# Pieces of 2048 instead of 1024 columns for the FFN's weights, rounded in their staging buffer

## The chip, the cores and the metric

The kernel runs on all 8 cores of one Trainium2 chip. Each core computes one of the 8 batch entries and holds all weights; the cores do not talk to each other. The metric is the time on the device in microseconds (us) of the slowest core. A core has the engines TensorE (PE; PEld is its weight load), VectorE (DVE), ScalarE (ACT), GpSimd (POOL) and SyncE (SP). Here SyncE issues nearly all DMAs, in order, and waits in its own queue for what a DMA needs.

## The reference, cut to what matters

```
x = x + layernorm(ssm(layernorm(x)))        # x: 4096 tokens x 1024, per core
x = x + layernorm(ffn(layernorm(x)))

ssm:  u = x W_in;  s = silu(x W_sel_in);  a, b, c, d = split(s W_sel_out)
      h[t] = sigmoid(a) h[t-1] + tanh(b) u;  y = (tanh(c) h + d_param sigmoid(d) u) W_out

weight_quant(w): m = clip(mean(|w|), 1e-5);  clip(round(w / m), -1, 1) * m
act_quant(x):    s = 127 / clip(max(|x|) per token, 1e-5);  clip(round(x s), -128, 127) / s

ffn:  h = act_quant(x) weight_quant(w1)     # w1: 4096 x 1024
      h = silu(depthwise_conv3(h) + b)      # over the tokens
      y = act_quant(h) weight_quant(w2)     # w2: 1024 x 4096
```

The quantised weights are -1, 0 or 1, kept as 8-bit floats (w1q, w2q, 32 KB of each partition's memory apiece). Each FFN matrix is read twice: once for the mean of its magnitudes, which must be complete, and once for the rounding.

## The kernel before, in words

The program has two parts, one after the other, each written out by loops that append instructions to one list for each engine; the order in the lists is the order of issue, and semaphores carry the dependences.

**The SSM part** is `half_step(H)`, H = 0 to 35: one group of 128 tokens enters in each half-step, and several groups are under way at once. Odd half-steps have the u and selection products of a pair of groups (`usel_mm`, L302 and L310), even ones the gates (`gates_mm`, L328). VectorE runs the recurrence (`recur`, L350 to L363), the statistics of the output product (`out_mm` L374, `out_stats` L382 and L384) and the residual add (`out_res`, L395); the next output product waits for that add. ScalarE normalises (xn, L280), evaluates Silu (selh, L321), and Tanh (bcg, L340, and ad, L344). x tiles are loaded two half-steps ahead into a ring of 11, and the result x2 is stored to memory.

**The FFN part** is a loop over n: 8 token blocks (f) times 32 channel tiles. For each n there is a first product of 8 matmuls (`w1_mm`, L728), its evacuation on ScalarE (`evac`, L734), a convolution in three operations (tap on ScalarE L753, L770, L776 and L781 on VectorE), Silu (L788), extremes (L796), and from n = 46 on the second product (`w2_mm`, L877) of the tiles of one block before. The first products wait for all of w1q and for the last bcg and ad.

**The weight work** is a third thread, the generator `weight_work`. It goes through a list of steps, one at each call of `next(work, None)`; these calls stand in both parts. A step is of one of four kinds: (0, p) sums the magnitudes of piece p of w1, (2, p) those of w2, (1, p) rounds a piece of w1, (3, p) one of w2. The sum is one ScalarE instruction (`abs_sum`, L557) with a read-out of its accumulator. A rounding (`rounded`) is two: multiply by 1/mean and add a large constant, so that the fraction falls away, from the staging buffer to one of two buffers kw (ScalarE in the SSM part, L543; GpSimd in the FFN part, L540), then take the sign, to w1q or w2q (always ScalarE, L547). The sign of a step is issued at the next step (the list `late`). The means are formed by VectorE and a matmul of ones (`mean_begin`, L513; `mean_end`, L520 to L524), in the half-step that follows the last sum.

Pieces have D = 1024 columns, 0.5 MB. Staging buffers: 8 of pool s, which lie in the memory of w2q, 7 of stgQ in that of w1q, 3 and later 4 of pool c. 14 pieces of w1 (`KEEP`) stay where they are between sum and rounding, the other 18 are read again. `issue(k + 12)` appends the loads of the steps up to 12 ahead as far as the pool has a free buffer; the DMA waits for the operation that freed it.

## Time and profile before

| | us |
|---|---|
| median of 3 runs (lowest, highest) | 1293.35 (1292.61, 1295.97) |
| profiled execution | 1298.81 |
| its span, slowest core (core 1) | 1297.2 |
| spans of the 8 cores | 1288.8 to 1297.2 |
| TensorE busy in the span | 1145.6 (88%) |
| VectorE busy | 1069.1 (82%) |
| ScalarE busy | 912.2 (70%) |
| GpSimd busy | 413.1 (32%) |

The share of busy time is an average over stages with different bounds. The SSM part runs until about 316 us, where the first L728 matmul starts; the first product of the second FFN matrix starts at 467.4 us; the last matmul ends some 8 us before the end. The times in the trace count from the first instruction of core 1, and all rows are of that core.

### The profile page before, as it was taken

The numbers are of one execution on the slowest core, as the hardware profiler recorded it, in microseconds if no ns is written. First come the engines' busy times: TensorE is split into PE (matmuls) and PEld (weight loads), VectorE is DVE, ScalarE is ACT, GpSimd is POOL, SyncE is SP. The second block draws the span as 40 slices with busy tenths as digits, with TensorE's granted clock in tenths as the row PEclk, the third lists the DMA queues.
The fourth block names the chain that finished last, engine by engine and source line by source line (L and its number), as shares of the span: only waits on it lengthen the run. The fifth ranks groups of instructions, "written<-read, shape, count | busy, mean of one in ns | idle before, by whom it ended". The sixth has DMA issues, their size and how long they took to land.

```text
span 1297.2 us, 17964 instructions; the slowest of 8 cores (1288.8 to 1297.2 us)
## 1 busy us (share of the span) xinstructions
PE 1145.6 (88%) x5896; PEld 583.9 (45%) x5896; DVE 1069.1 (82%) x2187; ACT 912.2 (70%) x1217; POOL 413.1 (32%) x647
## 2 busy tenths in 40 slices
PE   0378799988665789999999999999999999999997
PEld 0256667765222334444444444444444444444443
DVE  0268889986998899999989998998999899878761
ACT  0798989998798787677767767777776776666101
POOL 1124222221774113334433334433333442212232
PEclk9987878888899899999999999999999999999899
DMA  9997579994763112221222211121221111000122
GB/s 204 317 327 228 173 243 308 317 312 160 248 188 113 39 25 79 56 61 58 71 77 61 78 58 57 57 90 58 77 62 57 57 58 58 33 34 33 65 66 81
DMA packets 69867, 153.79 MB, mean 119 GB/s; under 512 B 34448, under 2 KB 34448, under 8 KB 69520
## 3 DMA queue, kind: packets, MB, share of 16 engines
q1 hardware_dynamic: 69344, 150.03, 37.2%
q0 software_dynamic: 432, 2.62, 1.2%
q8 instruction: 48, 0.79, 0.2%
q14 instruction: 43, 0.35, 0.1%
HBM read 114.36 MB, written 33.55 MB: 114 GB/s over the span
## 4 chain that ended last, share of the span: by engine, by line
PE 67%; DVE 14%; ACT 8%; DMA 4%; issue 3%; SPq 2%; POOL 1%; DVEq 0%; POOLq 0%; ACTq 0%
PE pF L877 32%; PE pO L728 27%; DMA stg<-w1T 4%; PE pF L328 3%; SPq L73 2%; PE pO L374 2%; DVE h L776 2%; DVE h L781 1%; DVE xs L395 1%; DVE hsc L358 1%; ACT w2q L547 1%; ACT h L788 1%; POOL kw L540 1%; ACT kw L543 1%; ACT hp L734 1%
## 5 line engine op out<-in xcount | busy, mean ns | idle before, releaser
L877 PE MATMUL pF<-w2q,h 128*128 128x512 fp8e4 x1984 | 465.5, 380 | 0.7 <-DVE h L856 0.7
L728 PE MATMUL pO<-xqT,w1q 128*128 128x512 bf16 x1792 | 426.9, 382 | 13.6 <-ACT hp L734 8.6
L877 PEld LDWEIGHTS pF<-w2q,h 128*128 128x128 bf16 x1984 | 194.2, 98 | 233.3 <-issue 4.3
L728 PEld LDWEIGHTS pO<-xqT,w1q 128*128 128x128 fp8e4 x1792 | 175.4, 98 | 229.8 <-issue 23.4
L734 ACT ACTIVATE hp<-pO 128x512 bf16<-128x512 f32 x224 | 133.3, 595 | 158.6 <-PE pO L728 158.6
L776 DVE SCALAR_TENSOR_TENSOR h<-hp,cwt,h 128x512 bf16<-128x512 bf16 x256 | 198.0, 774 | 36.3 <-ACT h L766 35.7
L753 ACT ACTIVATE bt<-hp,cwt 128x512 bf16<-128x512 bf16 x256 | 183.9, 718 | 7.0
L788 ACT ACTIVATE h<-h 128x1024 bf16<-128x1024 bf16 x128 | 134.6, 1051 | 60.1 <-DVE h L781 59.5
L849 DVE TENSOR_TENSOR h<-h,bc 128x512 bf16<-128x512 bf16 x256 | 143.9, 562 | 0.0
L781 DVE TENSOR_TENSOR h<-h,bt 128x512 bf16<-128x512 bf16 x256 | 131.2, 512 | 15.0 <-ACT bt L753 1.7
L908 POOL TENSOR_SCALAR sm<-sm 128x1 f32<-128x1 f32 x32 | 16.7, 521 | 357.4 <-DVE sm L900 357.4
L728 PE MATMUL pF<-xqT,w1q 128*128 128x512 bf16 x256 | 67.1, 414 | 33.0 <-ACT hp L734 29.2
L766 ACT ACTIVATE h<-hp,cbt,cwt 128x512 bf16<-128x512 bf16 x114 | 91.2, 800 | 0.0
L796 DVE TENSOR_TENSOR accP<-accP,h 128x1024 bf16<-128x1024 bf16 x120 | 86.3, 719 | 0.1
L918 ACT ACTIVATE yev<-pF,sm 128x1024 f32<-128x1024 f32 x31 | 37.2, 1201 | 67.8 <-POOL sm L913 67.8
L796 DVE TENSOR_TENSOR accN<-accN,h 128x1024 bf16<-128x1024 bf16 x120 | 84.4, 704 | 0.0
L921 POOL TENSOR_TENSOR yev<-yev,x2r 128x1024 f32<-128x1024 f32 x31 | 73.1, 2358 | 30.7 <-ACT yev L918 30.7
L328 PE MATMUL pF<-selh,wsoT_b 128*128 128x256 bf16 x512 | 73.5, 314 | 4.3 <-ACT selh L321 4.3
L748 POOL COPY hs<-hp 128x8 bf16<-128x8 bf16 x64 | 16.8, 263 | 175.3 <-ACT hp L734 175.3
L856 DVE TENSOR_SCALAR h<-h 128x512 bf16<-128x512 bf16 x248 | 71.0, 286 | 1.2
L287 PE MATMUL pT<-identb,xn 128*128 128x128 bf16 x256 | 24.6, 253 | 53.1 <-ACT xn L280 52.0
L310 PE MATMUL pF<-xinT,wselT_b 128*128 128x256 bf16 x512 | 66.5, 295 | 0.0
(149 smaller groups left out, 1527.6 us busy)
## 6 DMA issues: line engine op xcount, KB each, us to landing
stg<-w1T SPq DMA_DIRECT2D x40, 512.0 KB, 10.7
xs<-x SPq DMA_DIRECT2D x32, 512.0 KB, 8.3
stg<-w2T SPq DMA_DIRECT2D x32, 512.0 KB, 7.5
x2c<-xs SPq DMA_DIRECT2D x32, 512.0 KB, 8.5
stgC<-w2T SPq DMA_DIRECT2D x32, 512.0 KB, 5.2
x2r<-x2c SPq DMA_DIRECT2D x31, 512.0 KB
out<-yev SPq DMA_DIRECT2D x30, 512.0 KB, 2.9
x2q<-x2c SPq DMA_DIRECT2D x28, 512.0 KB, 3.7
```

The costliest lines, as they stand in the source:

```text
L328: t = P(lambda e, gi_=gi_, m=m, k=k: e.matmul(pF[:, at + 256 * gi_:at + 256 * (gi_ + 1)], wsoT[:, 1024 * k + 128 * m:1024 * k + 128 * (m + ...
L728: p_w1[n] = P(lambda e, k=k: e.matmul(bankW1(n), w1q[:, HD * k + 128 * c:HD * k + 128 * (c + 1)], xT[:, :, k, :], start=(k == 0), stop=(k ...
L734: a_ev[n] = A(lambda e: e.activation(hp3[:, n % 8, 2:514], bankW1(n), AF.Identity), *((v_stt[n - 8], a_bt[n - 8], g_sv[n // 4 - 2]) if n > ...
L753: a_bt[n] = A(lambda e: e.activation(bt[n % 3][:, :], hp3[:, n % 8, 1:513], AF.Identity, scale=cwt[:, 3 * c + 1:3 * c + 2]), v_cv[n - 3] i ...
L766: v_ts[n] = A(lambda e: e.activation(H_, hp3[:, n % 8, 0:512], AF.Identity, bias=cbt[:, c:c + 1], scale=cwt[:, 3 * c:3 * c + 1]), free, g_ ...
L776: v_stt[n] = V(lambda e: e.scalar_tensor_tensor(H_, hp3[:, n % 8, 2:514], cwt[:, 3 * c + 2:3 * c + 3], H_, OP.mult, OP.add), v_ts[n])
L781: v_cv[n] = V(lambda e: e.tensor_tensor(H_, H_, bt[n % 3][:, :], OP.add), v_stt[n], a_bt[n])
L788: a_si[n] = a_si[n - 1] = A(lambda e: e.activation(pair(n), pair(n), AF.Silu), v_cv[n])
L796: t = V(lambda e: e.tensor_tensor(acc[:, :], acc[:, :], pair(n), o), mm_tok[which], a_si[n])
L849: q_tok[m] = V(lambda e: e.tensor_tensor(piece(m), piece(m), bc2[f % 2][:, 128 * g:128 * (g + 1)].unsqueeze(1).to_broadcast([128, 4, 128]) ...
L877: p_w2[m] = P(lambda e, c=c, jj=jj, hid=hid: e.matmul(pb[:, 512 * jj:512 * (jj + 1)], hid, w2q[:, D * c + 512 * jj:D * c + 512 * (jj + 1)] ...
L921: g_fo[Gx] = G(lambda e: e.tensor_tensor(Y[:, :], Y[:, :], X2[:, 0:D], OP.add), *x2_ld[Gx], a_fa[Gx])
```

## The change

Pieces have DP = 2048 columns (1 MB), 16 to a matrix (NP). The rounding is done in place, in the staging buffer, so the buffers kw are gone and a staging buffer is free only after the sign, no longer after the rounding. There are 4 buffers in pool s, 3 in stgQ, 2 and later 3 in pool c; together they have the bytes of before. 7 pieces of w1 are kept. `issue` looks 6 steps ahead. The steps are half as many, and so the calls: in a half-step with H < 8 two instead of four, later one, and a second in each fourth (before: two, and a third in each second); in the FFN part one for each second n. The waste output of the sum is in 8-bit floats (junk8).

```diff
-    kw = [sb("kw%d" % k, D, F32) for k in range(2)]
-    stgC = [sb("stgC%d" % k, D, F32) for k in range(4)]
+    stgC = [sb("stgC%d" % k, DP, F32) for k in range(3)]
...
-    kqA = [stgC[3], sb("kqA1", D, F32)]
+    kqA = [stgC[2][:, D:DP], sb("kqA1", D, F32)]
+    junk8 = nc.alloc_sbuf_tensor_at("junk8", [128, DP], F8, offset=place[0])
...
-        KEEP = list(range(25, 32)) + [22, 23, 24] + list(range(18, 22))
-        r_order = list(range(31, 17, -1)) + list(range(18))
-        steps = [(0, p) for p in list(range(18)) + KEEP] + [(2, p) for p in range(3)]
-        for i in range(32):
+        KEEP = [13, 14, 15, 11, 12, 9, 10]
+        r_order = list(range(15, 8, -1)) + list(range(9))
+        steps = [(0, p) for p in list(range(9)) + KEEP] + [(2, p) for p in range(2)]
+        for i in range(NP):
             steps.append((1, r_order[i]))
-            if i + 3 < 32:
-                steps.append((2, i + 3))
-        steps += [(3, p) for p in range(32)]
+            if i + 2 < NP:
+                steps.append((2, i + 2))
+        steps += [(3, p) for p in range(NP)]
...
-                t = A(lambda e: e.activation(kf[:, :], src[:, :], AF.Identity, bias=rcc, scale=scale),
-                      kw_free[r], buf[3], v_mean[0], v_mean.get(1))
+                t = A(lambda e: e.activation(src[:, :], src[:, :], AF.Identity, bias=rcc, scale=scale),
+                      buf[3], v_mean[0], v_mean.get(1))
             def sign():
-                kw_free[r] = A(lambda e: e.activation(dst, kf[:, :], AF.Sign, bias=nrc,
-                                                      saturate=False), t, *toks)
-                put(kw_free[r])
+                put(A(lambda e: e.activation(dst, src[:, :], AF.Sign, bias=nrc, saturate=False),
+                      t, *toks))
...
-                issue(k + 12)
+                while late:
+                    late.pop(0)()
+                issue(k + 6)
                 assert issued[0] > k
                 at = source(k)
-                while late:
-                    late.pop(0)()
...
-                    release(buf, at, t)
+                    def put1(t, p=p, buf=buf, at=at):
+                        v_w1q[p] = t
+                        if at == "q":
+                            q_read[p] = t
+                        release(buf, at, t)
...
-            next(work, None)
...
-            if H < 8:
+            if H < 8 or H % 4 == 3:
                 next(work, None)
...
-            if H < 8 or H % 2:
-                next(work, None)
...
-            next(work, None)
+            if n % 2 == 0:
+                next(work, None)
```

Three places in the order of issue matter below.

TensorE at the end of the SSM part, before: gates (L328) of the last pair but one, an output product, then the mean of w2 (L520, from wsum), and the last u and selection products behind it.

```order
L374 MATMUL pO<-woutT_b,ysb_92 128x512 x4
L287 MATMUL pT<-identb,xn_81 128x128 x8
L328 MATMUL pF<-selh,wsoT_b 128x256 x32
L374 MATMUL pO<-woutT_b,ysb_92 128x512 x4
L520 MATMUL pT<-wsum,ones 128x1
L302 MATMUL pT<-xinT_62,winT_b 128x256 x16
L310 MATMUL pF<-xinT_62,wselT_b 128x256 x32
```

And now:

```order
L376 MATMUL pO<-woutT_b,ysb_89 128x512 x4
L289 MATMUL pT<-identb,xn_78 128x128 x8
L522 MATMUL pT<-wsum,ones 128x1
L330 MATMUL pF<-selh,wsoT_b 128x256 x32
L376 MATMUL pO<-woutT_b,ysb_89 128x512 x4
L304 MATMUL pT<-xinT_62,winT_b 128x256 x16
L312 MATMUL pF<-xinT_62,wselT_b 128x256 x32
```

The matmul of the mean has moved ahead of the gates, one half-step up.

ScalarE from the last selh to the first evacuation, before:

```order
L321 ACTIVATE selh<-pF 128x1024
L547 ACTIVATE w1q<-kw_64,consts 128x1024
L543 ACTIVATE kw_63<-stgC_68,consts,wcons 128x1024
L547 ACTIVATE w2q<-kw_63,consts 128x1024
L543 ACTIVATE kw_64<-stgC_67,consts,wcons 128x1024
L340 ACTIVATE bcg<-pF 128x1024
L547 ACTIVATE w2q<-kw_64,consts 128x1024
L543 ACTIVATE kw_63<-stgC_66,consts,wcons 128x1024
L344 ACTIVATE ad<-pF 128x1024
L547 ACTIVATE w2q<-kw_63,consts 128x1024
L543 ACTIVATE kw_64<-stgC_65,consts,wcons 128x1024
L547 ACTIVATE w2q<-kw_64,consts 128x1024
```

And now, up to the evacuation (L734):

```order
L323 ACTIVATE selh<-pF 128x1024
L547 ACTIVATE w1q<-stg_97,consts 128x2048
L543 ACTIVATE stgC_65<-stgC_65,consts,wcons 128x2048
L342 ACTIVATE bcg<-pF 128x1024
L346 ACTIVATE ad<-pF 128x1024
L547 ACTIVATE w2q<-stgC_65,consts 128x2048
L543 ACTIVATE stgC_64<-stgC_64,consts,wcons 128x2048
L547 ACTIVATE w2q<-stgC_64,consts 128x2048
L543 ACTIVATE stgC_63<-stgC_63,consts,wcons 128x2048
L734 ACTIVATE hp<-pF 128x512
```

Ahead of ad there stood three signs and three roundings of 1024 columns behind selh; now it is one of each, of 2048.

SyncE in the last third of the SSM part, before (stg are the weight buffers, xs the x tiles in, x2c the tiles out):

```order
L73 DMA stg_97<-w2T 128x1024
L73 DMA stg_98<-w1T 128x1024
L73 DMA xs_71<-x 128x1024
L73 DMA x2c<-xs_73 128x1024
L73 DMA stg_102<-w2T 128x1024
L73 DMA stg_101<-w1T 128x1024
L73 DMA stg_103<-w2T 128x1024
L73 DMA xs_72<-x 128x1024
L73 DMA x2c<-xs_74 128x1024
```

And now:

```order
L75 DMA stg_96<-w1T 128x2048
L75 DMA xs_67<-x 128x1024
L75 DMA x2c<-xs_69 128x1024
L75 DMA stg_94<-w2T 128x2048
L75 DMA xs_68<-x 128x1024
L75 DMA x2c<-xs_70 128x1024
L75 DMA stg_95<-w1T 128x2048
L75 DMA stg_97<-w2T 128x2048
```

One load of 1 MB stands where two or three of 0.5 MB stood, and two in each fourth half-step.

## Rows read from the trace of the kernel before

**Rows 1.** The page's first line.

```profile
span 1297.2 us, 17964 instructions; the slowest of 8 cores (1288.8 to 1297.2 us)
```

**Rows 2.** Windows by stage: engines' busy us (x count), PEclk, DMA share, GB/s.

```profile
33.00:97.00 64.00, 36.15 (x275) 27.93 (x276) 30.35 (x53) 53.35 (x83) 10.25 (x29) 0.90 1.00 322
...
180.00:285.00 105.00, 97.05 (x733) 74.04 (x732) 96.82 (x170) 96.19 (x114) 28.91 (x85) 0.81 0.94 302
285.00:316.00 31.00, 24.27 (x173) 17.98 (x170) 20.47 (x36) 26.44 (x29) 3.94 (x9) 0.86 0.46 155
...
345.00:410.00 65.00, 42.53 (x168) 15.58 (x168) 62.58 (x97) 58.67 (x79) 48.88 (x39) 0.95 0.59 177
...
467.00:1290.00 823.00, 816.44 (x3808) 372.57 (x3808) 707.23 (x1535) 533.68 (x733) 264.84 (x357) 1.00 0.20 60
```

**Rows 3.** Groups by line: form, count | busy us, mean ns | idle before.

```profile
L557 ACT ACTIVATE junk<-stg 128x1024 bf16<-128x1024 f32 x54 | 56.6, 1049 | 10.2 <-DMA stg<-w1T 8.6
...
L918 ACT ACTIVATE yev<-pF,sm 128x1024 f32<-128x1024 f32 x31 | 37.2, 1201 | 67.8 <-POOL sm L913 67.8
L547 ACT ACTIVATE w1q<-kw,consts 128x1024 fp8e4<-128x1024 f32 x32 | 36.6, 1143 | 0.2
...
L437 ACT ACTIVATE x2q<-x2q,consts,sm 128x1024 f32<-128x1024 f32 x28 | 34.5, 1233 | 1.2 <-DVE sm L434 0.6
...
L543 ACT ACTIVATE kw<-stg,consts,wcons 128x1024 f32<-128x1024 f32 x22 | 27.1, 1231 | 0.8 <-DVE wcons L524 0.8
...
L935 ACT ACTIVATE yev<-pF,sm 128x512 f32<-128x512 f32 x2 | 1.4, 774 | 12.6 <-POOL sm L913 12.6
```

**Rows 4.** Waits, 180 to 285 us: total us, times, longest.

```profile
PE pO L374 <- DVE xs L395: 7.9, 7, 1.1
ACT bcg L340 <- PE pF L328: 4.8, 7, 0.7
```

**Rows 5.** ScalarE in time: start, us, operation, [idle before <-releaser].

```profile
234.69 1.02 ACT L340 ACTIVATE bcg<-pF 128x1024 bf16<-128x1024 f32 x1 [0.61 <-PE pF L328]
...
306.51 1.02 ACT L321 ACTIVATE selh<-pF 128x1024 bf16<-128x1024 f32 x1 [1.05 <-PE pF L310]
...
314.99 1.00 ACT L344 ACTIVATE ad<-pF 128x1024 f32<-128x1024 f32 x1
...
323.71 0.60 ACT L734 ACTIVATE hp<-pF 128x512 bf16<-128x512 f32 x1 [0.92 <-PE pF L728]
```

**Rows 6.** TensorE in order of time, at the seam.

```profile
299.34 3.32 PE L302 MATMUL pT<-xinT,winT_b 128*128 128x256 bf16 x16 [1.61 <-DVE wcons L522]
...
307.68 3.65 PE L328 MATMUL pF<-selh,wsoT_b 128*128 128x256 bf16 x32 [0.34 <-ACT selh L321]
...
316.14 7.03 PE L728 MATMUL pF<-xqT,w1q 128*128 128x512 bf16 x24 [3.77 <-ACT ad L344]
323.00 1.03 PE L374 MATMUL pO<-woutT_b,ysb 128*128 128x512 bf16 x4
```

**Rows 7.** VectorE in order of time, at the seam.

```profile
312.40 0.70 DVE L382 BATCH_NORM_STATS2 sm<-pO 128x6 f32<-128x512 f32 x1 [1.21 <-PE pO L374]
...
316.03 0.43 DVE L350 TENSOR_SCALAR ad<-ad 128x512 f32<-128x512 f32 x1 [2.08 <-ACT ad L344]
...
324.14 0.70 DVE L382 BATCH_NORM_STATS2 sm<-pO 128x6 f32<-128x512 f32 x1 [2.34 <-PE pO L374]
```

**Rows 8.** DMA issues, 240 to 270 us, with median us to landing.

```profile
stg<-w1T SPq DMA_DIRECT2D x5, 512.0 KB, 9.9
```

**Rows 9.** VectorE where the mean of w1 is formed.

```profile
98.97 0.19 DVE L513 TENSOR_REDUCE wsum<-wsum 128x1 f32<-128x32 f32 x1 [2.98 <-ACT junk L557]
```

**Rows 10.** GpSimd's roundings, line L540: duration ns min/median/max.

```profile
L540 POOL TENSOR_SCALAR kw<-stgC,wcons,consts x26: 1189/1872/3129, 327.8 to 405.7; 128x1024 f32<-128x1024 f32 x26
```

**Rows 11.** VectorE in order of time, beside GpSimd's roundings.

```profile
396.85 1.53 DVE L796 TENSOR_TENSOR accP<-accP,h 128x1024 bf16<-128x1024 bf16 x1
...
398.96 0.68 DVE L796 TENSOR_TENSOR accN<-accN,h 128x1024 bf16<-128x1024 bf16 x1
```

More of the change, by code:

```diff
@@ L26 @@
 NH4 = 72
+DP = 2048
+NP = 16
 LAG = 6
@@ L151, in build_program @@
     place[0] = w2q_at
-    stg = [sb("stg%d" % k, D, F32) for k in range(8)]
+    stg = [sb("stg%d" % k, DP, F32) for k in range(4)]
     assert place[0] <= w2q_at + 32 * D
     place[0] = w1q_at
-    stgQ = [sb("stgQ%d" % k, D, F32) for k in range(7)]
+    stgQ = [sb("stgQ%d" % k, DP, F32) for k in range(3)]
     place[0] = both_end
@@ L464, in build_program @@
         v_w1q, v_w2q, v_mean, v_part = Z(34), Z(34), {}, []
[L468 to L471 removed]
+        KEEP = [13, 14, 15, 11, 12, 9, 10]
+        r_order = list(range(15, 8, -1)) + list(range(9))
+        steps = [(0, p) for p in list(range(9)) + KEEP] + [(2, p) for p in range(2)]
+        for i in range(NP):
             steps.append((1, r_order[i]))
[L473 to L477 removed]
+            if i + 2 < NP:
+                steps.append((2, i + 2))
+        steps += [(3, p) for p in range(NP)]
+        pool = {"s": deque((stg[k], "wp%d" % k, None) for k in range(4)),
+                "c": deque((stgC[k], "wc%d" % k, None) for k in range(2))}
         staged, issued = {}, [0]
[L479 removed]
+        s_last = [None] * 4
         def source(k):
             h, p = steps[k]
[L484 to L485 removed]
+            return None if h == 1 and p in KEEP else "q" if h == 0 and p >= 13 else (
+                "c" if h == 3 or h == 0 and p >= 11 else "s")
         def issue(upto):
@@ L990, in build_program @@
         g_z[0] = G(lambda e: e.memset(hs4[:, 1, :, :], 0.0))
-        q.wait("t", a_bc[NB - 1], a_ad[NB - 1], *v_w1q[0:32])
+        q.wait("t", a_bc[NB - 1], a_ad[NB - 1], *v_w1q[0:NP])
         w1_mm(0)
@@ L1075, in build_program @@
                     hold_scale()
-            next(work, None)
+            if n % 2 == 0:
+                next(work, None)
             if n == 31:
-                q.wait("v", v_w2q[31], *kw_free, *d_x2[NG - 5:NG])
+                q.wait("v", v_w2q[31], *d_x2[NG - 5:NG])
                 q.wait("a", *d_x2[NG - 5:NG])
```

48 lines of the change are left out of this document (20 added, 28 removed).

## The prediction

> **What bounds the kernel now.** I read the page's first lines first [rows 1]: the profiled execution spans 1297.2 us (1298.81 us with what lies around it), against a median of 1293.35 us of the three timed runs. So sums below are differences against this trace, and I take them off the median unchanged. Then the busy time by stage [rows 2]. From 467 us on, TensorE is busy 816.4 of 823 us: the two FFN products set the pace there, the change touches none of their instructions, and this stage only moves as a block with the moment at which it starts. Everything is therefore decided before 467 us. Four stages lie there:
> - 33 to 97 us: DMA share 1.00 at 322 GB/s, TensorE 36.2, VectorE 30.4, ScalarE 53.4 of 64 us. Memory traffic is the bound.
> - 180 to 285 us (steady SSM stage): TensorE 97.1, VectorE 96.8, ScalarE 96.2 of 105 us. The waits say which closes the loop [rows 4]: TensorE waits for VectorE's residual add (L395) seven times in 105 us, once in two half-steps, so two half-steps take 15.0 us. ScalarE itself waits for TensorE's gates seven times (4.8 us): once in each period it has caught up. ScalarE is not in the loop.
> - 285 to 316 us, and on to 345: the seam between the two programs. TensorE is busy 24.3 and VectorE 20.5 of 31 us; it is a chain from engine to engine.
> - 345 to 410 us: VectorE 62.6 and ScalarE 58.7 of 65 us, with GpSimd rounding w2.
>
> **The change, cost by cost.** *ScalarE's fixed cost.* The same function with 512 and 1024 columns takes 774 and 1201 ns [rows 3], so 0.834 ns per column. A piece of 2048 columns then takes about 1049 + 854 = 1903 ns for the sum of magnitudes (two of 1024: 2098), 1231 + 854 = 2085 for the rounding (2462), 1143 + 854 = 1997 for the sign (2286). In place costs nothing extra: L437 works in place with the same form and takes 1233 ns [rows 3]. Successive instructions overlap by about 0.1 us, so a pair saves about 0.1 to 0.2, 0.3 and 0.2 us. Over 32, 19 and 32 pairs that is some 17 us of ScalarE's time. In the steady stage ScalarE is not in the loop, so this buys nothing there, if its order does no harm. Worst case by hand: between selh and bcg ScalarE now issues one rounding, one sign and one sum of magnitudes of 1024 columns (3.4 us by their rows, 3.3 with the overlap and the read-out of the sum) and then idles 0.61 us [rows 3, 5]: 3.9 us of room. Afterwards at most a sign and magnitudes of 2048 columns stand there, 3.8 us. A half-step with two calls can overrun this by about 0.4 us (an estimate: two calls are 5.8 us); xn, which stands behind bcg, is taken by TensorE only behind an output product, so this is covered too. I book 0; bounds 0 and 0.4 us in each of some 12 periods, +5 us.
>
> *Start.* Bytes ahead of the last piece of w1 are the same (ten x tiles, w_out, 16 MB of w1), and the DMA engines never pause [rows 2], so it lands at the same time. But its magnitudes now take 0.9 us more behind the landing, VectorE already waits 2.98 us for them [rows 9], and selh and so the gates move behind them: 0.4 to 0.8 us late. I book +0.6.
>
> *The seam, first part.* The mean of w2 is now asked for one half-step earlier, ahead of gates(14) instead of ahead of the last u product (the TensorE rows of the section on the change). There TensorE waited 1.61 us for VectorE's wcons [rows 6]. VectorE then takes wcons while TensorE runs gates. The u and selection products (299.34 to 306.5) start 1.6 us earlier; selh, at 306.51 [rows 5], is at about 304.8.
>
> *The seam, second part.* From selh to the last tanh (ad) ScalarE had three roundings and three signs of 1024 columns and bcg ahead of it: selh 306.51, ad 314.99 [rows 5]. Now it has one sign, one rounding, bcg: 304.8 + 0.95 + 1.9 + 2.0 + 0.9 = 310.5, about the time at which the gates (305.7 + 3.65 [rows 6]) are done. VectorE waited 2.08 us for ad at 316.03, and TensorE's first FFN product too, at 316.14 after 3.77 us [rows 6, 7]. What is late next is VectorE's own work ahead of the recurrence: the statistics of out_mm(29), now at 312.40, which moves with the products to about 310.5 and takes some 1.6 us until the recurrence can start, so the recurrence starts at about 312.1 (3.9 us earlier); the FFN product starts at about 311.4 (4.7 us earlier). Its three tiles, 6.9 us, lie ahead of the next output product, 323.00 [rows 6], which gates VectorE's wait at 324.14 [rows 7]: 318.4 instead, 4.6 us earlier. ScalarE's first evacuation, 323.71 [rows 5], has two signs and two roundings of 2048 columns between ad and itself, 7.8 us: 319.2, 4.5 us earlier. All three paths give 3.9 to 4.7 us. Term: -4.6 us; bounds -1.6 (only the first part) and -6.
>
> *The w2 rounding beside the first FFN products.* 26 GpSimd roundings of 1024 columns become 13 of 2048. Alone one takes 1.19 us, in the median 1.87 [rows 10]. VectorE's accP at 396.85 takes 1.53 us where accN at 398.96 takes 0.68 [rows 11]: about 0.8 us is spent blocked, once per rounding. Twice the data in half as many instructions blocks the same sum, 1.6 us at a time. VectorE is 96% busy in this stage, so ScalarE's saving of 0.2 us per pair (2.6 us in all) mostly falls into its waits. The longer pieces make both engines' turns coarser. I book 0; bounds -3 and +5 us (0.4 us per piece).
>
> The Trainium skill (SBUF — State Buffer, Who interferes with whom) says that GpSimd and VectorE take this pair as an exclusive lock for a whole instruction. That would make each block as long as the instruction that holds it; the trace agrees in that the blocked time is a constant 0.8 us. By this rule the sum is the one I used.
>
> *Stores and queues.* The weight loads on SyncE fall from 114 to 57 instructions by the lists of steps, each of twice the size; the x loads and x2c stores between them keep their places. A buffer is now free after the sign, which is issued one step later, not after the rounding. SyncE waits in order, so the x load behind it waits too, up to 2 us more; it is used two half-steps (15 us) later and lands in about 11 us: covered.
>
> For the first tiles behind the seam VectorE is still free in part and ScalarE is not; two pairs of signs of 0.2 us each count there, -0.4 us.
>
> Sum: +0.6 - 4.6 - 0.4 = -4.4 us, so 1293.35 - 4.4 = about 1289.0 us.
>
> **Rivals.** *A. The gain is given back beside w2's rounding.* For it: VectorE has nothing to spare there, and a block of 1.6 us makes ScalarE's Silu wait, which already waits for VectorE. Against: total blocked time is unchanged. 0.35 us in each of 13 pieces is 4.5 us: 1293.5 us.
>
> *B. More than forecast.* ScalarE's wait and saving both turn into time at 345 to 410 us (-2.6), and the start shortens. For the second the trace has little: pieces of 0.5 MB already run at 322 GB/s with no pause [rows 2]. A rate 3% higher would shorten the 64 us by 2 us. Together: about 1284.5 us.
> The Trainium skill (DMA: Bandwidth & Descriptors, Bandwidth) asks for transfers of at least 1 MiB to reach three quarters of the peak, which speaks for B's second half; the trace, in which the queue is never empty, speaks against it, and a gain would need more than 322 GB/s in the stage from 33 to 97 us.
>
> *C. Slower: loads come late in the steady stage.* There were eight buffers of 0.5 MB, now there are four of 1 MB. A load is issued three steps ahead of its use; there are five steps in four half-steps (30 us), so that is 18 us on average and 15 us at the tightest, minus 2 us for the sign that frees the buffer: 13 us. A 0.5 MB piece lands in 9.9 us there [rows 8] with the DMA at 0.94 of its time [rows 2]; one of 1 MB needs its extra 0.5 MB at 302 GB/s, 1.7 us: 11.6 us. That leaves 1.4 us. If landing instead grows with the size (19.8 us), three steps take about 22 us instead of 18, 1.3 us more in each of the 14 steps that still load: +18 us, 1307 us. It decides from a landing time of about 14 us on; from there each microsecond costs about 4 us in all.
>
> *D. The seam is bound by something else.* If VectorE's chain of statistics and x2 stores, not ad, sets the end, only the first part stays: -1.6 + 0.6, 1292.3 us.
>
> **How the numbers follow.** Forecast as worked out 0.47 (own range 1287 to 1291); A 0.14; B 0.14; C 0.12 (1295 to 1307); D 0.13. Around 1289.0 the bound for a measurable change (0.3%, 3.9 us) lies at 1289.5, so about six tenths of the forecast count as faster: 0.28 + 0.14 (B) + a remainder of 0.04 where A or D come only in part = 0.46. Within 0.3%: 0.19 + most of A and D, 0.35. Slower: C, and 0.07 for costs at the bounds (ScalarE late in each period, +5), 0.19. The range of 8 in 10 runs from 1282 (B with the seam's bound) to 1300 (C in part).
>
> **What would show it.** Right: the steady period stays 15.0 us and the first L728 product starts near 312 us instead of 316.14; TensorE no longer waits 1.61 us for wcons; the stage from 467 us is as long as before and starts 4 to 5 us earlier. Wrong: ScalarE waits for DMA stg<-w1T or stg<-w2T between 200 and 290 us (C); the stretch from the first L728 product to the start of the stage in which TensorE is full, 316 to 467 us now, grows by more than 2 us (A); the DMA rate at 33 to 97 us rises above 322 GB/s (B); ad is early but the evacuation is not (D).

## The result, and the profile after

| | before | after |
|---|---|---|
| median of 5 runs (lowest, highest), us | 1293.35 (1292.61, 1297.93) | 1286.42 (1285.50, 1288.52) |
| ratio of the times, 95% interval | | 0.9938 (0.9922 to 0.9955) |
| profiled execution, us | 1298.81 | 1287.95 |
| span of its slowest core, us | 1297.2 (core 1) | 1286.3 (core 5) |

The kernel is 0.6% faster, some 7 to 8 us where 4.4 were forecast. (A few executions of most kernels here were disturbed and are left out of the comparisons.)

The slowest core is another one in each profile, so stages are compared as means over the eight cores. The marks are the first matmul of the mean of w1, the residual add of group 27, the first L728 product, the first evacuation L734, the first L877 product, the last one and the end. The left column is a moment, the others are the time from one mark to the next, worked out from the starts in the trace. Every experiment of the next section has its row.

```
us                mean w1  to add 27  to L728  to L734  to L877  to last L877  to end    span
before               98.4      201.9     11.1      7.6    143.9         820.1     8.9  1292.1
after                95.7      196.9      7.3      9.2    145.0         819.8     9.1  1283.0
after_again          95.5      197.4      7.5      9.2    145.1         819.6     8.9  1283.1
packets_4k           97.7      197.7      7.5      9.6    144.1         820.7     9.1  1286.4
scalar_halves        98.5      199.6      7.4      9.5    147.7         820.4     9.0  1292.2
pool_halves          95.2      196.7      7.3      9.2    143.6         821.0     9.1  1282.1
fill8                95.1      193.9      7.3      9.2    145.1         819.4     8.9  1278.9
odd_calls            96.5      195.9      7.3      9.2    143.8         821.0     8.9  1282.6
mean_late            96.2      196.4      7.9      8.7    145.6         819.8     8.9  1283.4
seam_less            95.3      196.4      7.5      9.2    145.2         819.8     9.1  1282.4
before_fill8_copy    98.5      196.6     10.8      7.6    143.8         819.8     8.9  1286.0
all_halves_copy     100.0      200.4      7.8      9.7    143.9         820.6     9.3  1291.6
best1_copy           95.8      197.4      7.3      9.2    143.0         820.4     9.1  1282.2
fill8_copy           95.4      194.3      7.5      9.2    145.0         819.6     8.9  1279.9
```

The changed kernel gains 2.7 us up to the mean, 5.0 up to the add of group 27 and 3.8 up to the first FFN product, and gives 1.6 and 1.1 us back behind it. Comparing after with after_again, the same program twice, a mean repeats within 0.5 us.

In five of these profiles two neighbouring cores have a granted clock of 0.81 in much of the SSM part; the last section has them. The same means over the other six cores:

```
us                mean w1  to add 27  to L728  to L734  to L877  to last L877  to end    span
before               98.3      201.4     10.6      7.6    144.0         820.1     8.9  1291.0
packets_4k           97.7      197.2      7.6      9.5    144.0         820.7     9.2  1285.9
scalar_halves        98.3      197.8      7.4      9.5    147.8         820.4     9.1  1290.4
all_halves_copy      99.8      199.0      7.4      9.7    143.8         820.5     9.4  1289.7
best1_copy           95.8      194.2      7.3      9.2    143.2         820.7     8.9  1279.4
```

By these rows the change gains 4.6 us instead of 5.0 up to the add of group 27, 3.3 instead of 3.8 at the seam, and 8.0 instead of 9.1 in the span.

The same stretches of the changed kernel as in [rows 2], slowest core: PE busy (x), PEld, DVE, ACT, POOL, then granted clock, DMA share and GB/s.

```profile
33.00:97.00 64.00, 36.07 (x281) 28.06 (x282) 32.13 (x58) 53.28 (x56) 11.97 (x32) 0.90 1.00 331
180.00:285.00 105.00, 88.03 (x750) 70.09 (x749) 95.87 (x172) 89.13 (x77) 29.51 (x84) 0.96 0.97 309
...
335.00:400.00 65.00, 45.79 (x169) 17.27 (x167) 61.70 (x98) 57.83 (x70) 37.34 (x28) 0.84 0.52 167
457.00:1280.00 823.00, 814.73 (x3802) 371.83 (x3800) 706.71 (x1531) 531.89 (x730) 265.60 (x360) 1.00 0.20 60
```

Three things stand out against [rows 2]: the first rate is 331 GB/s instead of 322, ScalarE is busy 89.1 instead of 96.2 of 105 us, and TensorE's clock there is 0.96 instead of 0.81. The last is a trap. The kernel before, same stretch, cores 0 and 3:

```profile
180.00:285.00 105.00, 95.31 (x726) 74.02 (x732) 96.78 (x170) 96.20 (x112) 28.55 (x84) 0.81 0.97 307
180.00:285.00 105.00, 86.56 (x734) 68.94 (x733) 95.74 (x169) 95.39 (x112) 29.60 (x84) 0.95 0.98 308
```

Only cores 0 and 1 had 0.81, and core 1, the slowest, is the one that the prediction read. Its steady period of 15.0 us isn't that of the other six, whose periods are 14.3 us with single ones of 15.1 to 16.1. In the timed executions the two kinds of core go by the mean clock, 0.95 or 0.97. Of the 48 executions of the kernel before that the experiments are compared with, the 23 without a core at 0.95 have a median of 1292.9 us. The changed kernel's without one have 1286.2 and, in after_again, 1286.5. So 6 to 7 us of the gain are there without any lower clock, and what goes beyond it depends on how many executions had one.

ScalarE's forms (groups by line and form, 100 to 300 us, changed kernel), which answer to [rows 3]:

```profile
L555 ACT ACTIVATE junk<-stg 128x2048 fp8e4<-128x2048 f32 x15 | 28.6, 1905 | 0.1
L543 ACT ACTIVATE stg<-stg,consts,wcons 128x2048 f32<-128x2048 f32 x11 | 23.0, 2093 | 2.6 <-DVE wcons L526 2.6
L547 ACT ACTIVATE w1q<-stg,consts 128x2048 fp8e4<-128x2048 f32 x11 | 22.0, 1997 | 0.0
```

Forecast were 1903, 2085 and 1997 ns. The one wait of this weight work is for wcons; there is none for a DMA between 180 and 285 us.

### The profile page after: what moved, and what is told of

The parts are those of the page before. It is cut to its first block, busy times and chain, and to the rows that moved or that the text cites. A ratio compares the mean times of both kernels' runs of the same rounds, so it can differ in the third digit from the quotient of the medians.

```text
span 1286.3 us, 17584 instructions; the slowest of 8 cores (1279.5 to 1286.3 us)
## 1 busy us (share of the span) xinstructions
PE 1125.3 (87%) x5896; PEld 574.6 (45%) x5896; DVE 1069.5 (83%) x2187; ACT 892.8 (69%) x1102; POOL 402.4 (31%) x634
## 4 chain that ended last, share of the span: by engine, by line
PE 64%; DVE 18%; ACT 9%; DMA 4%; issue 3%; POOL 1%; SPq 0%; DVEq 0%; POOLq 0%; ACTq 0%
PE pF L877 33%; PE pO L728 27%; DMA stg<-w1T 4%; DVE xs L397 2%; DVE h L776 2%; PE pF L330 2%; ACT junk L555 2%; DVE h L781 1%; DVE hsc L360 1%; DVE h L770 1%; PE pO L376 1%; ACT h L788 1%; ACT bt L753 1%; DVE ysb L365 1%; DVE accP L796 1%
## 5 line engine op out<-in xcount | busy, mean ns | idle before, releaser
L877 PE MATMUL pF<-w2q,h 128*128 128x512 fp8e4 x1984 | 465.3, 380 | 0.7 <-DVE h L856 0.7
L728 PE MATMUL pO<-xqT,w1q 128*128 128x512 bf16 x1792 | 426.4, 381 | 13.3 <-ACT hp L734 8.2
L877 PEld LDWEIGHTS pF<-w2q,h 128*128 128x128 bf16 x1984 | 194.2, 98 | 233.0 <-issue 3.7
L728 PEld LDWEIGHTS pO<-xqT,w1q 128*128 128x128 fp8e4 x1792 | 175.3, 98 | 229.0 <-issue 22.2
L734 ACT ACTIVATE hp<-pO 128x512 bf16<-128x512 f32 x224 | 133.3, 595 | 157.5 <-PE pO L728 157.4
L776 DVE SCALAR_TENSOR_TENSOR h<-hp,cwt,h 128x512 bf16<-128x512 bf16 x256 | 193.4, 755 | 36.3 <-ACT h L766 35.6
L908 POOL TENSOR_SCALAR sm<-sm 128x1 f32<-128x1 f32 x32 | 16.7, 521 | 357.8 <-DVE sm L900 357.8
L728 PE MATMUL pF<-xqT,w1q 128*128 128x512 bf16 x256 | 68.7, 429 | 26.9 <-ACT hp L734 26.9
L796 DVE TENSOR_TENSOR accP<-accP,h 128x1024 bf16<-128x1024 bf16 x120 | 82.1, 684 | 0.2 <-ACT h L788 0.2
L748 POOL COPY hs<-hp 128x8 bf16<-128x8 bf16 x64 | 16.1, 252 | 200.5 <-ACT hp L734 200.2
L770 DVE TENSOR_SCALAR h<-hp,cwt,cbt 128x512 bf16<-128x512 bf16 x142 | 68.7, 484 | 1.8 <-ACT hp L734 1.8
L376 PE MATMUL pO<-woutT_b,ysb 128*128 128x512 bf16 x128 | 35.2, 400 | 39.2 <-DVE xs L397 34.5
```

The source lines that it names most:

```text
L728: p_w1[n] = P(lambda e, k=k: e.matmul(bankW1(n), w1q[:, HD * k + 128 * c:HD * k + 128 * (c + 1)], xT[:, :, k, :], start=(k == 0), stop=(k ...
L734: a_ev[n] = A(lambda e: e.activation(hp3[:, n % 8, 2:514], bankW1(n), AF.Identity), *((v_stt[n - 8], a_bt[n - 8], g_sv[n // 4 - 2]) if n > ...
L770: v_ts[n] = V(lambda e: e.tensor_scalar(H_, hp3[:, n % 8, 0:512], cwt[:, 3 * c:3 * c + 1], cbt[:, c:c + 1], OP.mult, OP.add), free, g_re[n ...
L776: v_stt[n] = V(lambda e: e.scalar_tensor_tensor(H_, hp3[:, n % 8, 2:514], cwt[:, 3 * c + 2:3 * c + 3], H_, OP.mult, OP.add), v_ts[n])
L796: t = V(lambda e: e.tensor_tensor(acc[:, :], acc[:, :], pair(n), o), mm_tok[which], a_si[n])
L877: p_w2[m] = P(lambda e, c=c, jj=jj, hid=hid: e.matmul(pb[:, 512 * jj:512 * (jj + 1)], hid, w2q[:, D * c + 512 * jj:D * c + 512 * (jj + 1)] ...
```

## The experiments

Those whose names end in _copy leave out the transposition: 28 transposing DMAs of the FFN part are plain copies of the same size, so what the FFN part computes from group 4 on isn't the reference's; fill8 against fill8_copy shows that this moves no stage by more than 0.5 us (the ratios are 0.9918 and 0.9924).

**after_again**: the changed kernel once more.

> The changed kernel unaltered, as the yardstick for the other kernels of this call. Its profile against that of the kernel before, medians over the eight cores: the mean of w1 is formed at 95.7 us instead of 98.5, the first L728 product starts at 300.1 instead of 311.2, the first L877 product at 454.3 instead of 463.0. Both theories expect the same here: a time 6 to 9 us below the kernel before, and these three moments within 1 us on the median core.

Ratio 0.9938 (0.9918 to 0.9957): the result repeats.

**packets_4k**:

```diff
-    staged[k] = buf + (q.dma("sy", buf[0][:, :], src[:, DP * p:DP * (p + 1)], ...),)
+    q.dma("sy", buf[0][:, 0:D], src[:, DP * p:DP * p + D], ...)
+    staged[k] = buf + (q.dma("sy", buf[0][:, D:DP], src[:, DP * p + D:DP * (p + 1)], ...),)
```

> The changed kernel with each load of 2048 columns issued as two loads of 1024 columns into the two halves of the buffer, so DMA packets of 4 KB as before; all computing as in the changed kernel. Theory: the start came earlier because packets of 8 KB move 26.5 bytes per ns and those of 4 KB 25.8. Then the rate from 33 to 97 us falls from about 335 back to about 323 GB/s, the mean of w1 comes 2 to 3 us later (98 to 99 us) and the whole is 2 to 4 us slower than the changed kernel. Rival: the start is earlier for another reason (order of the loads, ScalarE's fixed costs), then the mean of w1 stays within 0.7 us of 95.7 and the time within 1 us.

Ratio 0.9956 (0.9942 to 0.9969). From the start of the changed kernel 2.0 to 2.2 us are gone, and 1.1 us behind the first L877 product; up to the add of group 27 nothing is lost on the six cores without the clock of 0.81 (197.2 against 197.4 us). The DMA view of core 5, 33 to 97 us, of this kernel and then of the changed one:

```profile
DMA packets 5726, 20.89 MB, mean 326 GB/s; under 512 B 637, under 2 KB 637, under 8 KB 5720
```

```profile
DMA packets 3497, 21.20 MB, mean 331 GB/s; under 512 B 387, under 2 KB 387, under 8 KB 1436
```

The reader is to see the count under 8 KB: all packets in the one, two in five in the other. Over all cores the rates are 321 to 327 and 331 to 339 GB/s; a packet of 4 KB takes 159 ns in the median, one of 8 KB 309, less than twice that. The theory holds, with the mean of w1 at 97.7 us, just short of the 98 to 99 expected.

**scalar_halves**:

```diff
-    put(A(lambda e: e.activation(dst, src[:, :], AF.Sign, bias=nrc, saturate=False), t, *toks))
+    for n in range(2):
+        t2 = A(lambda e, n=n: e.activation(dst[:, D * n:D * (n + 1)], src[:, D * n:D * (n + 1)],
+                                           AF.Sign, bias=nrc, saturate=False), t, *toks)
+    put(t2)
 ...  # the rounding and the sum of magnitudes likewise, with a column of wsum for each half
```

> The changed kernel with each of ScalarE's weight operations (sum of magnitudes, rounding, sign) issued as two instructions of 1024 columns in the same place; loads, buffers, order of the steps and GpSimd's roundings unaltered. It gives back some 17 us of ScalarE's time. Theory of the prediction (ScalarE isn't in the loop of the SSM part): from the mean of w1 to the first L728 product within 1 us of the changed kernel's 204 us, the ramp up to the first L877 0 to 2.6 us longer, the whole 0 to 3 us slower. Rival: ScalarE's saving is what shortened the SSM part; the late selh lets TensorE wait, and the clock is granted at half speed more often (4 stretches of 3.4 us between 150 and 300 us on most cores before, 2 after), then that stretch grows by 3 us or more, and the whole by 4 us or more.

Ratio 1.0000 (0.9987 to 1.0013): the whole gain is gone with ScalarE's saving. The rival's total is right (8 us against the yardstick), its place is not. Against after_again 3.0 us are lost up to the mean, none at the seam, 2.9 from the first L728 to the first L877 product and 0.8 from there to the last. The 2.2 us up to the add of group 27 are mostly no work of ScalarE's: cores 0 and 1 have the clock of 0.81 in this profile and none has it in after_again. On the other six it is 0.4 us (197.8 against 197.4; 0.9 against after), and from the mean to the first L728 product 205.2 us, within 1 us of the yardstick's 204.9 as the theory of the prediction has it. Single periods of 14.9 and 15.4 us at the full clock show that ScalarE is in the loop now and then; but there are fewer stretches at half the clock, none to two on each of these cores against two to four. ScalarE in time at the start (start, us, [idle before <-releaser]), core 4, the last two pieces of w1, in the changed kernel:

```profile
87.03 1.91 ACT L555 ACTIVATE junk<-stg 128x2048 fp8e4<-128x2048 f32 x1 [0.36 <-DMA stg<-w1T]
...
90.87 1.91 ACT L555 ACTIVATE junk<-stg 128x2048 fp8e4<-128x2048 f32 x1 [0.23 <-DMA stg<-w1T]
```

and in halves:

```profile
89.58 1.05 ACT L560 ACTIVATE junk<-stg 128x1024 fp8e4<-128x1024 f32 x1
...
90.81 1.06 ACT L560 ACTIVATE junk<-stg 128x1024 fp8e4<-128x1024 f32 x1
...
93.47 1.04 ACT L560 ACTIVATE junk<-stg 128x1024 fp8e4<-128x1024 f32 x1
...
94.70 1.06 ACT L560 ACTIVATE junk<-stg 128x1024 fp8e4<-128x1024 f32 x1
```

The last load lands at the same time (91.5 and 91.7 us on the median core). In the changed kernel ScalarE waits for it and is done 2.1 us later; in halves it has no gap and is done 4.3 us later. At this rate of loading ScalarE is the next bound of the start.

**pool_halves**:

```diff
+    for n in range(2):
+        t = G(lambda e, n=n: e.tensor_scalar(src[:, D * n:D * (n + 1)], src[:, D * n:D * (n + 1)],
+                                             scale, rcc, OP.mult, OP.add), ...)
```

> The changed kernel with GpSimd's rounding of w2 in the FFN part issued as two instructions of 1024 columns, the sign on ScalarE still one of 2048. Theory (from the prediction's rival A): the blocks of VectorE of 1.6 us are what made the ramp from the first L728 to the first L877 product 3 us longer than before; then it shrinks by 2 us or more and the whole gets 2 us or more faster than the changed kernel. Rival: the total of blocked time counts, not its grain (accP 1104 to 681 ns in the mean, but xqmB 754 to 2381), and the ramp is longer because the first L728 runs ahead of what gates the first evacuation; then ramp and time stay within 1 us.

Ratio 0.9932 (0.9914 to 0.9949), the same as the changed kernel. Groups by line of core 5, 330 to 400 us, changed kernel and halves:

```profile
L539 POOL TENSOR_SCALAR stgC<-stgC,wcons,consts 128x2048 f32<-128x2048 f32 x10 | 28.5, 2856 | 1.3 <-DMA stgC<-w2T 1.3
L444 DVE TENSOR_SCALAR xqmB<-x2q,sm 128x1024 bf16<-128x1024 f32 x2 | 4.8, 2379 | 0.0
```

```profile
L540 POOL TENSOR_SCALAR stgC<-stgC,wcons,consts 128x1024 f32<-128x1024 f32 x19 | 34.4, 1819 | 0.0
L444 DVE TENSOR_SCALAR xqmB<-x2q,sm 128x1024 bf16<-128x1024 f32 x3 | 2.3, 754 | 0.5 <-ACT x2q L439 0.5
```

VectorE's quantisation takes 2379 ns where 754 are its own time: it is blocked for 1.6 us, about the time that the prediction had for one piece. (So far the trace agrees with the Trainium skill, SBUF — State Buffer, Who interferes with whom, by which the lock is held for a whole instruction.) The stretch up to the first L877 product gets 1.5 us shorter, less than the 2 us of the theory and more than the 1 us of the rival. That up to the last one gets 1.4 us longer, in the tail behind the last L728 product (87.7 to 89.4 us), and the whole stays within 1 us, as the rival has it.

**fill8**:

```diff
+    if 12 <= H <= 33 and H % 2 == 0:
+        q.wait("t", pT1_free[0])
+        for _ in range(8):
+            P(lambda e: e.matmul(pT1[:, 0:512], woutT[:, 0:128], woutT[:, 0:512], start=True, stop=True), inc=False)
     if go is not None:
         out_mm(go)
```

> The changed kernel with 8 matmuls of 128x512 more on TensorE in each even half-step from H = 12 to 32, just ahead of the output product, into the bank of u, which is free there; TensorE waits 2.2 us at this place for VectorE's residual add. Their result isn't used. Theory: the periods of 15.4 to 16 us among those of 14.3 us are those in which the clock was granted at half speed for 3.4 us while the gates ran, after this wait; with the wait filled the clock stays at full speed from about 150 to 300 us, every period is 14.3 us, and the first L728 product starts 2 to 3 us earlier than in the changed kernel. Rival: the long periods come from ScalarE's order or a late load, and the low clock is only their companion; then they stay, and the time is the same within 0.7 us or longer, as the matmuls get in the way.

Ratio 0.9918 (0.9894 to 0.9941), the fastest here: 1283.61 us beside 1294.19 of the kernel before. TensorE in time in the changed kernel, core 3, first a period at full clock and then one of the long ones:

```profile
190.63 1.02 PE L376 MATMUL pO<-woutT_b,ysb 128*128 128x512 bf16 x4 [2.36 <-DVE xs L397]
191.49 0.61 PE L289 MATMUL pT<-identb,xn 128*128 128x128 bf16 x8
191.94 3.66 PE L330 MATMUL pF<-selh,wsoT_b 128*128 128x256 bf16 x32
...
204.93 1.14 PE L376 MATMUL pO<-woutT_b,ysb 128*128 128x512 bf16 x4 [2.17 <-DVE xs L397]
205.86 1.06 PE L289 MATMUL pT<-identb,xn 128*128 128x128 bf16 x8
206.71 4.84 PE L330 MATMUL pF<-selh,wsoT_b 128*128 128x256 bf16 x32
```

The same work takes 3.66 and 4.84 us; from 205.7 us on, behind a wait of 2.17 us, half the clock (1.2 of 2.4 GHz) was granted. The wait at 190.63 was as long and had no such consequence. What decides between the two isn't shown. With the matmuls in place, same core, L645 being these:

```profile
204.72 1.46 PE L645 MATMUL pT<-woutT_b 128*128 128x512 bf16 x6
206.62 1.02 PE L376 MATMUL pO<-woutT_b,ysb 128*128 128x512 bf16 x4 [0.44 <-DVE xs L397]
207.48 0.61 PE L289 MATMUL pT<-identb,xn 128*128 128x128 bf16 x8
207.93 3.66 PE L330 MATMUL pF<-selh,wsoT_b 128*128 128x256 bf16 x32
```

On all eight cores all periods from group 9 on are 14.3 us, the last 13.4, and group 9 to group 27 takes 127.8 us (130.0 to 131.7 in after_again); the granted clock of core 3 from 180 to 285 us is 1.00. The first L728 product starts 3.5 to 4.0 us earlier than in after and after_again, more than the 2 to 3 us expected; of this 2.7 to 3.0 us come between group 9 and group 27. The time is 2.8 us below the 1286.4 us of odd_calls, which was timed beside it. The theory holds.

**odd_calls**:

```diff
-    if n % 2 == 0:
+    if n % 2 == 1:
         next(work, None)
```

> The changed kernel with the weight work of the FFN part called at odd n instead of even n. ScalarE's sign of 2.0 us then stands behind the evacuation of an odd tile instead of between that of an even one and tap, Silu and evacuation of the odd one. Theory: the ramp (first L728 to first L877, 154.3 us, 151.3 before) grew in part because sign and Silu fall into the same tile; then it shrinks by 1 to 2.5 us. Rival: VectorE alone sets the ramp's pace and ScalarE's order doesn't matter, then the ramp stays within 0.7 us.

Ratio 0.9939 (0.9921 to 0.9957). First L728 to first L877 is 153.0 instead of 154.3 us, and the last L877 product comes 1.4 us later behind that again. ScalarE's order matters for the ramp, as the theory has it, and it buys nothing.

**mean_late**:

```diff
-    mean_end(len(v_part) - 1)
+    if len(v_part) == 1 or held_mean:
+        mean_end(len(v_part) - 1)
+    else:
+        held_mean.append(H)
```

> The changed kernel with the mean of w2 formed one half-step later, where it stood before, everything else in place. The prediction's term for the place of the mean was 1.6 us: then the first L728 product starts 1.6 us later than in the changed kernel (about 301.8 instead of 300.2 on the median core) and TensorE waits about 1.6 us for wcons ahead of the last u product. Theory now: VectorE's recurrence and the residual adds run beside it and are as late, so the moment moves by less than 0.7 us.

One run, 1286.42 us. The first L728 product comes 0.4 to 0.6 us later after the add of group 27 and the first evacuation not at all (16.6 us, 16.5 and 16.7 in the two runs of the changed kernel): the place of the mean is worth 0.5 us at most.

**seam_less**:

```diff
-    if H < 8 or H % 4 == 3:
+    if H < 8 or H % 4 == 3 and H < 35:
         next(work, None)
```

> The changed kernel without the call of the weight work at the end of the last half-step, so that one pair of sign and rounding (2.0 and 2.1 us on ScalarE) ahead of the first evacuation L734 goes to the FFN part, where GpSimd rounds it. Theory: between the last tanh and the first evacuation ScalarE has 7.8 us of weight work and then waits 1.65 us for a join that VectorE's output statistics reach last; ScalarE isn't what gates it, so the first evacuation stays within 0.5 us of its place (9.2 us behind the first L728 product), and the ramp gets 0 to 1 us longer for the piece that GpSimd has to do more. Rival: ScalarE's work gates the evacuation, then it comes 1 us or more earlier.

One run, 1285.73 us. The evacuation keeps its place, 9.2 us behind the first product, and the stretch up to L877 its 145.2 us. ScalarE's weight work isn't what gates it.

**before_fill8_copy**: the edit of fill8 in the kernel before.

> The kernel before with 8 matmuls of 128x512 more in each even half-step from H = 12 to 32 ahead of the output product (their result isn't used). In all four kernels of this call the 28 transposing DMAs of the FFN part are plain copies of the same size, so what the FFN computes from group 4 on is not the reference's; the SSM part is untouched by that. Question: what the change gained in the steady SSM stage, where periods are 14.3 us with some of 15.4 and 16.0 before (15.0 throughout on cores 0 and 1), and 14.3 with some of 15.4 after. Theory: the low clock made all of the long periods; then all periods are 14.3 us here too and from the residual add of group 9 to that of group 27 there are 127.8 us as in fill8 (132.7 on most cores before). Rival: ScalarE's longer queue made part of them (the 16.0 have no counterpart after the change), then periods of 14.9 to 15.5 us stay at full clock and the stretch is 129.5 us or more.

Ratio 0.9977 (0.9962 to 0.9993). Up to about 240 us nearly all periods are 14.3 us, on cores 0 and 1 too, and to the add of group 27 it takes 196.6 us instead of 201.9. One to three periods of 14.7 to 16.4 us behind that stay on five cores (group 9 to 27: 129.1 to 132.2 us there, 128.2 and 128.3 on the other three, fill8 127.8). By the numbers the rival's condition is met, but not its cause. Core 2 in its longest period, the window and VectorE's statistics of an incoming x tile in it:

```profile
266.50:283.00 16.50, 13.49 (x112) 10.12 (x112) 13.83 (x26) 14.78 (x18) 4.32 (x12) 1.00 1.00 316
```

```profile
274.95 0.69 DVE L266 BATCH_NORM_STATS2 sm<-xs 128x6 f32<-128x512 f32 x1 [1.80 <-DMA xs<-x]
```

The clock is 1.00, and VectorE waits 1.80 us for the load of the tile. Such waits, 0.3 to 1.8 us, stand between 255 and 280 us on exactly the five cores with long periods and not on the three without; the kernel before has them on core 6 alone, and no variant of the changed kernel has one between 150 and 300 us. So the clock made most of the long periods and late x loads the rest; on the cores with neither, the change is worth 0.5 us between group 9 and group 27. From the mean of w1 to the add of group 27 it is still worth 2.7 us with the matmuls in both kernels (196.6 to 193.9; 2.3 against fill8_copy), 0.5 to 0.9 of them ahead of group 9; without them it was 5.0. The times are 8.0 us apart (medians of 1291.7 here and 1283.7 in fill8_copy).

**all_halves_copy**: packets_4k, scalar_halves and pool_halves together.

> The changed kernel with every operation back at 1024 columns (loads as pairs of 1024, ScalarE's three operations and GpSimd's rounding as pairs), so that of the change only the order, the buffers and the rounding in place are left; transposing DMAs as plain copies. Theory: the order alone gains 3.3 us between the residual add of group 27 and the first L728 product (7.3 us instead of 10.6), loses 1.6 us between that product and the first evacuation and some 3 us more up to the first L877; the SSM part up to the first L728 product is as long as in scalar_halves or 1 to 3 us longer, and the whole is the same as before or up to 3 us slower, ratio 1.000 to 1.003. Rival: the order is worth the 4.6 us of the prediction's seam term by itself, ratio 0.997 or less.

Ratio 1.0011 (0.9995 to 1.0027), as the theory has it: the new order, with its buffers and the rounding in place, gains nothing alone. It does gain 3.3 us at the seam (7.8 instead of 11.1 us) and 1.5 us ahead of it, and loses 1.6 at the start, 2.1 up to the first evacuation and 0.9 in the rest; without the cores at 0.81, two in each profile, it is 3.2 at the seam and 2.4 ahead of it. Further steps lost behind the evacuation (3 us expected) were not seen.

**best1_copy**: fill8, pool_halves and odd_calls together.

> The changed kernel with three edits together: 8 matmuls more in the even half-steps (fill8), GpSimd's rounding in two halves (pool_halves), the weight work of the FFN part at odd n (odd_calls); transposing DMAs as plain copies. Theory: against fill8_copy the ramp gets 1.2 to 2.5 us shorter, but this is given back behind it (in the tail at 1190 us, where a stretch of low clock of 3.4 or 6.8 us decides over 1.7 us), so the whole is within 1.5 us of fill8_copy. Rival: they add up, and it is 2 us or more faster.

Ratio 0.9945 (0.9923 to 0.9967), fill8_copy 0.9924 (0.9899 to 0.9949). From the first L728 to the last L877 product it is 1.2 us shorter than fill8_copy: 2.0 us shorter up to the first L877 product, 0.8 longer behind it. In the profiled run cores 4 and 5 had the clock of 0.81 and periods of 15.8 us, which is why its mean to the add of group 27 is 3 us longer. The two ratios differ for the same reason: the executions without such cores have medians of 1284.4 and 1283.6 us, within the 1.5 us of the theory. The edits don't add up, and fill8 alone stays the best.

## Why the prediction was right, and where only its sum was

The direction is right and 1286.42 us lies in the range of 8 in 10 (1282 to 1300), 0.6 us below the forecast's own range (1287 to 1291). The size is a little over half of what was measured (-4.4 forecast; ratio worth -8.0; profiles' means -9.1, or -8.0 without the cores at 0.81), and most terms were off. That the sum came this near is in part luck: gains booked at nothing and losses booked at nothing partly cancel.

- *Start, +0.6 forecast, measured -2.7.* The step "it lands at the same time" failed. The last piece of w1 lands at 91.5 instead of 96.9 us on the median core; with packets of 4 KB it would be 94.2. Half of it is thus the size of the packets. The other half is not ScalarE's (91.7 in scalar_halves). The loads issued ahead of the last piece are the same in number and size, as the prediction says, but when that piece has landed, the DMA engines have moved 27.5 MB in the kernel before and 26.9 in packets_4k (means of the cores, from the packets in the traces). At 323 GB/s the difference is 2.1 us, an estimate: loads issued behind the last piece were served before it was complete. The magnitudes end 2.1 us behind the landing as forecast, and the mean's matmul, behind an output product that by the profile itself waits for wsum, takes back another 2 us. TensorE of core 5:

```profile
94.87 1.87 PE L376 MATMUL pO<-woutT_b,ysb 128*128 128x512 bf16 x4 [3.42 <-DVE wsum L515]
96.53 1.06 PE L289 MATMUL pT<-identb,xn 128*128 128x128 bf16 x8
97.39 0.53 PE L522 MATMUL pT<-wsum,ones 128*128 128x1 f32 x2
```

  This was rival B's second half. "The queue is never empty" was no argument against it: a full queue shows that the engines are busy, not how much they move, nor for whom. (The Trainium skill, DMA: Bandwidth & Descriptors, Bandwidth, asks for 1 MiB and more; the trace agrees in direction, 321 to 326 against 331 to 339 GB/s on this chip's eight cores, some 3%.)
- *Steady stage, 0 forecast, measured -5.0 with what precedes it, -4.6 without the cores at 0.81.* The reading "ScalarE is not in the loop, so this buys nothing" holds up in the main: giving ScalarE's time back costs 0.4 to 0.9 us on the six comparable cores. What failed is the step from there to 0 for the stage, which left out the clock and the loads of x. It was read from one core at a clock of 0.81. Of the 4.6 us, 2.5 lie between group 9 and group 27. On the other six cores of the kernel before, every period there over 14.6 us but one holds a stretch at half the clock; there are three to five such periods on a core, up to 16.1 us, after the change two or three of up to 15.4. With TensorE's wait filled in both kernels, and on the cores where no x load is late, 0.5 us of the 2.5 are left. Ahead of group 9 it is 2.1 us, 0.5 to 0.9 with the wait filled. Why the kernel before loses more to the clock, and what is left ahead of group 9, stay open; about half of the 4.6 (2.4, all_halves_copy) comes without any larger piece. The test named in the prediction, that the period stays 15.0 us, couldn't tell: on cores at the full clock it is 14.3 us, with single longer ones, before and after.
- *Seam, first part, -1.6 forecast, at most -0.5.* The 1.61 us wait for wcons [rows 6] did vanish from TensorE; ScalarE's rounding now waits 2.6 us for it, and by mean_late the place of the mean is worth 0.5 us at most.
- *Seam, second part, -4.6 forecast.* The first L728 product gained 3.8 us, behind an ad that TensorE no longer waits for, and that is the order's doing (7.3 to 7.9 us in every variant of it). The first evacuation gained 2.2 us only (18.7 to 16.5). Rival D is right in this half. The forecast had all three paths nearly equal. TensorE, ScalarE and VectorE of core 5, which answer to [rows 5 to 7]:

```profile
301.78 5.34 PE L728 MATMUL pF<-xqT,w1q 128*128 128x512 bf16 x24
309.30 1.02 PE L376 MATMUL pO<-woutT_b,ysb 128*128 128x512 bf16 x4 [2.18 <-DVE xs L397]
```

```profile
300.45 1.02 ACT L346 ACTIVATE ad<-pF 128x1024 f32<-128x1024 f32 x1 [0.55 <-PE pF L330]
...
311.01 0.60 ACT L734 ACTIVATE hp<-pF 128x512 bf16<-128x512 f32 x1 [1.65 <-PE pO L376]
```

```profile
303.44 0.37 DVE L352 TENSOR_SCALAR ad<-ad 128x512 f32<-128x512 f32 x1
...
307.87 1.28 DVE L397 SCALAR_TENSOR_TENSOR xs<-pO,sm,xs 128x1024 f32<-128x1024 f32 x1
310.85 0.70 DVE L384 BATCH_NORM_STATS2 sm<-pO 128x6 f32<-128x512 f32 x1 [1.69 <-PE pO L376]
```

  The three tiles no longer lie ahead of the output product: they end at 307.12 and it waits 2.18 us for the residual add. VectorE's statistics, recurrence and add are the chain now, as the prediction said would come next, but its length had been counted only up to the recurrence.
- *Rounding of w2 in the FFN part, 0 forecast, measured about +1.1 (rival A in part).* The grain of GpSimd's pieces costs 1.5 us (pool_halves). ScalarE's saving is worth 2.6 us here (145.1 against 147.7), the -2.6 of rival B and more than the 0.4 booked. It is so only beside GpSimd's long pieces: beside halves the same splitting of ScalarE's work costs 0.8 us from the first L728 to the first L877 product (152.8 in pool_halves, 153.6 in all_halves_copy, which has the smaller packets too). The test named in the prediction (first L728 to the full stage growing by more than 2 us) came true: 151.5 to 154.2.
- *From the full stage on, 0 forecast.* It holds: 820.1 and 819.8 us, TensorE busy 814.7 of 823.
- *Rival C* needed a landing time of 14 us; a piece of 1 MB of w1 lands in 9.5 us in the median (240 to 270 us), one of w2 in 13.2, and ScalarE waits for none.

So the largest cause is the one that the first line of the prediction's cost list had: ScalarE's fixed cost, with its durations right to 8 ns. Without it nothing of the gain is left (scalar_halves). Against after_again, on the six comparable cores, it is worth 2.8 us at the start, 0.4 in the steady stage, 3.0 from the first L728 to the first L877 product and 0.8 behind it. The prediction looked for it in the steady stage, where it hardly is, and booked 0.4 us in the others. The new order, booked as the whole gain, gives 3.2 us at the seam and 2.4 ahead of it, and loses most of it again: 1.5 at the start, 2.1 up to the first evacuation and 0.7 in the rest (all_halves_copy, six cores).

## What to carry to other kernels

Before a stage's period is taken from the slowest core, look at the granted clock of all cores there; and before two profiles are compared stage by stage, leave out the cores that have another clock in one of them. Here that turned 2.2 us that looked like ScalarE's into 0.4. An engine that isn't in the loop of one stage can decide in others, the start and the ramp here. Where TensorE waits for two microseconds in every period, cheap matmuls into a free bank can pay: 2.8 us here, on top of the change.

## What the runs showed of the hardware

- Five of the fourteen profiles have two neighbouring cores (0 and 1, 2 and 3, or 4 and 5) with a granted clock of 0.81, nearly without a break from some moment between 121 and 144 us to one between 281 and 302 us. It costs these 1.5 to 6 us between group 9 and group 27, and 11 us where the added matmuls run (periods of 15.8 instead of 14.3 us). By the mean clock (0.95 instead of 0.97) the compared executions of the kernel before had such cores in 12 of 13 on one chip and in 13 of 35 on two others; on the last chip the median with them is 1296.8 us, without them 1292.7. On the first chip the four variants of the changed kernel had them in 7 of 24; whether the change makes them rarer is open. In all_halves_copy, cores 1 and 2, 180 to 285 us:

```profile
180.00:285.00 105.00, 85.72 (x731) 67.81 (x732) 97.04 (x172) 98.38 (x116) 29.75 (x84) 0.97 0.93 301
180.00:285.00 105.00, 94.73 (x711) 72.42 (x716) 95.93 (x168) 94.08 (x112) 27.95 (x83) 0.81 0.91 290
```

  What decides on it isn't settled. The Trainium skill (TensorE: Matmul & The Clock Gate, Seeing it yourself) tells of a current limiter at 13/16 of the clock that takes a whole die when three of its cores run dense matmuls; the level agrees (0.81), the rest doesn't: here it takes two cores of a die at 90% busy, and in the FFN part, with all eight cores 99% busy, the granted clock is 1.00.
- A gain ahead of a stage that TensorE fills can be taken back far behind it: pool_halves, odd_calls and packets_4k all pay 1.0 to 1.5 us between the last L728 and the last L877 product. Near 1195 us TensorE waits twice for the last tiles' scales, and half the clock is granted for a while in all of them. The first wait is 2.2 to 2.3 us everywhere, the second 0.6 to 0.9 us where the stretch takes 87.7 us and 1.0 to 2.2 us where it takes 89.2 to 89.5.
